# A graph layer followed by a Mamba and expert layer on 8 cores: interleaving of graph products with the block pipeline, order of the closing scan, and filler products

**Trace summary.** One profiled execution on the slowest core, in us unless ns is written; L12 is line 12 of the kernel. 1 busy time (PEld: TensorE's weight loads), 2 busy tenths in 40 slices (PEclk: granted clock), 3 DMA queues, 4 the chain that ended last, 5 costly groups with the idle time before them and its releaser, 6 DMA issues.

```text
span 328.0 us, 5317 instructions; the slowest of 8 cores (322.7 to 328.0 us)
## 1 busy us (share of the span) xinstructions
PE 284.1 (87%) x1460; PEld 244.2 (74%) x1460; DVE 213.5 (65%) x477; ACT 178.4 (54%) x333; POOL 122.7 (37%) x161
## 2 busy tenths in 40 slices
PE   0489999989999799999999999884779388999994
PEld 0368888878988687878878788673557267999994
DVE  0469999852428256394967758887677853587652
ACT  0325521212026266595958768799886734977450
POOL 1427788772010101240606142245188018842000
PEclk9999999999999999999999999979659776999999
DMA  6899999940300030302103030400400000000001
GB/s 155 225 372 327 340 350 339 342 178 12 118 0 3 0 132 1 134 1 92 41 10 124 1 132 1 134 0 1 138 1 2 0 0 3 1 2 0 2 0 37
DMA packets 6912, 30.75 MB, mean 94 GB/s; under 512 B 856, under 2 KB 1632, under 8 KB 4704
## 3 DMA queue, kind: packets, MB, share of 16 engines
q1 hardware_dynamic: 6448, 29.90, 27.3%
q10 hardware_dynamic: 432, 0.49, 0.9%
HBM read 29.86 MB, written 0.52 MB: 93 GB/s over the span
## 4 chain that ended last, share of the span: by engine, by line
PE 51%; DVE 14%; issue 13%; POOL 8%; ACT 7%; DMA 4%; DVEq 1%; POOLq 0%; SPq 0%; ACTq 0%
PE ps L64 15%; PE ps L731 15%; PE ps L828 5%; PE ps L848 5%; PE ps L711 4%; DMA xrow<-x 4%; DVE ps L1427 4%; ACT ps L1170 2%; DVE arena L1413 2%; ACT shared L1166 1%; PE ps L805 1%; PE ps L940 1%; POOL shared L545 1%; PE ps L724 1%; POOL shared L540 1%
## 5 line engine op out<-in xcount | busy, mean ns | idle before, releaser
L731 PE MATMUL ps<-zw,arena 128*128 128x256 f32 x512 | 116.9, 381 | 0.0
L731 PEld LDWEIGHTS ps<-zw,arena 128*128 128x128 f32 x512 | 95.7, 190 | 13.8 <-issue 1.7
L1427 DVE SCALAR_TENSOR_TENSOR ps<-shared,vec,ps 128x256 f32<-128x256 f32 x96 | 38.4, 484 | 19.0 <-ACT ps L1170 19.0
L1359 DVE TENSOR_REDUCE shared<-arena 128x256 f32<-128x2048 f32 x8 | 29.7, 3714 | 3.6 <-DMA arena<-adj_t 3.5
L589 POOL TENSOR_TENSOR arena<-arena,shared 128x1024 f32<-128x1024 f32 x6 | 14.1, 2357 | 46.8 <-ACT ps L1170 46.8
L64 PE MATMUL ps<-shared_parts,arena_parts 128*128 128x256 f32 x192 | 27.1, 303 | 0.7 <-DVE shared_parts L1621 0.7
L64 PEld LDWEIGHTS ps<-shared_parts,arena_parts 128*128 128x128 f32 x192 | 26.2, 211 | 0.8 <-issue 0.8
L828 PE MATMUL ps<-shared,win 128*128 128x256 f32 x112 | 25.3, 379 | 0.0
L64 PE MATMUL ps<-arena_parts,shared_parts 128*128 128x256 f32 x192 | 24.3, 283 | 0.0
L64 PEld LDWEIGHTS ps<-arena_parts,shared_parts 128*128 128x128 f32 x192 | 23.5, 192 | 0.3 <-issue 0.3
L828 PEld LDWEIGHTS ps<-shared,win 128*128 128x128 f32 x112 | 21.3, 190 | 2.9
(11 more groups left out here) (195 smaller groups left out, 502.4 us busy)
## 6 DMA issues: line engine op xcount, KB each, us to landing
arena<-adj_t SPq DMA_DIRECT2D x16, 1024.0 KB, 31.0
arena<-w SPq DMA_DIRECT2D x16, 512.0 KB, 4.2
xrow<-x SPq DMA_DIRECT2D x4, 512.0 KB, 11.2
win<-w_in SPq DMA_DIRECT2D x1, 1024.0 KB, 30.9
wout<-w_out SPq DMA_DIRECT2D x1, 512.0 KB, 28.5
shared<-gnn_wt ACTq DMA_DIRECT2D x1, 256.0 KB, 8.0
wx<-w_x SPq DMA_DIRECT2D x1, 256.0 KB, 29.2
shared<-w_dt SPq DMA_DIRECT2D x1, 256.0 KB, 27.2
```

The lines of the kernel that those rows point to most:

```text
L731: ins = pe.matmul(ps[:, GNN_BANK[k], i * D:(i + 1) * D], arena[t // TB][:, j, (t % TB) * P:(t % TB + 1) * P], zw[:, j, :], start=start, st ...
L1359: dve.tensor_reduce(colsum[:, i % 2, 0, :], arena[b][:, HEAD:NT, :].rearrange("p j l -> p l j"), AX, ALU.add).then_inc(cols_summed, 1)
L1427: ins = dve.scalar_tensor_tensor(u, stage[:, i, j:j + BL], vcol(V_CW + TAPS * i + j), u, ALU.mult, ALU.add)
```

**Starting point.**

| what | value |
|---|---|
| median of 3 runs | 328.56 us (327.0 to 329.14) |
| profiled execution, its own time | 329.58 us |
| its span, slowest core (core 1) | 328.0 us; cores 322.7 to 328.0 |
| TensorE busy | 284.1 us (87%) |
| VectorE busy | 213.5 us (65%) |
| ScalarE busy | 178.4 us (54%) |
| GpSimd busy | 122.7 us (37%) |
| share of the chain that ended last: PE, DVE, issue, POOL, ACT, DMA | 51, 14, 13, 8, 7, 4% |
| granted TensorE clock, mean of core 1 | 0.952 |

**Computes.**

```python
x = x + gnn(layernorm(x), adj)          # x: (2048, 256), adj: (2048, 2048)
x = x + ffn(layernorm(x))

def gnn(x, adj, W, b):
    a = adj + eye
    d = sum(a, axis=1) ** -0.5
    return relu((d[:, None] * a * d[None, :]) @ x @ W.T + b)

def ffn(inputs):                        # D_MODEL 256, D_IN 512, N 16, DT_RANK 32, K 4, E 8
    x1 = mamba_block(rmsnorm(inputs, w_rms1)) + inputs
    return moe(rmsnorm(x1, w_rms2)) + x1

def mamba_block(x):
    xs, res = split(x @ W_in)
    xs = silu(causal_depthwise_conv(xs, K=4) + conv_b)
    dt, Bm, Cm = split(xs @ W_x)
    delta = softplus(dt @ W_dt + b_dt); A = -exp(A_log)
    y = selective_scan(xs, delta, A, Bm, Cm, Dp)
    return (y * silu(res)) @ W_out

def selective_scan(u, delta, A, Bm, Cm, Dp):
    dA = einsum('bld,dn->bldn', delta, A)
    dBu = einsum('bld,bld,bln->bldn', delta, u, Bm)
    dA_cs = exp(reverse_cumsum(shift(dA)))
    x = cumsum(dBu * dA_cs) / (dA_cs + 1e-12)
    return einsum('bldn,bln->bld', x, Cm) + u * Dp

def moe(x):
    g = softmax(x @ W_gate)
    h = silu(einsum('bld,edh->bleh', x, W1) + b1)
    return einsum('ble,bled->bld', g, einsum('bleh,ehd->bled', h, W2) + b2)
```

**Patch.**

- In the block pipeline the 5 graph products that stood behind the transposes become 1, and the cuts of a round are `at+3, at+24, at+24, at+25` where they were `at+3, at+20, at+22, at+25`.
- GpSimd's second pooling addition of the next block moves ahead of the root of this block's rows; only the last addition stays behind it.
- The loads of `vectors` and `gnn_b` move from ScalarE's queue at the start to the main queue, behind the adjacency and ahead of the weights.
- The flag is made by a comparison on 128 partitions, a TensorE product with ones and a ScalarE copy, in place of a TensorE transpose, a VectorE maximum and a VectorE comparison.
- The scan of the late rows (`al`) goes ahead of the product of `a_own` with the gate `th0`, and the first `w_out` tile is released after the late product `al * tl`.
- `keep_clock` issues 23 products for 14 ahead of `w_out`, and 9 for 6 behind it.

```diff
@@ sync
             for b in LOADS:
                 sync.dma_start(arena[b][:, 0:HEAD, :], adj_t[b, :, 0:HEAD]).then_inc(adj_head[b], 16)
                 sync.dma_start(arena[b][:, HEAD:NT, :], adj_t[b, :, HEAD:NT]).then_inc(adj_tail[b], 16)
+            for to, of in ((vec[:, :], vectors), (gb[:, :], gnn_b.partition_broadcast(P))):
+                sync.dma_start(to, of).then_inc(early_loaded, 16)
@@ gpsimd, in pool_second
                 me.did(pool.tensor_tensor(poolsum[:, 0, :], poolsum[:, 0, :], poolsum[:, 1, :], ALU.add))
+
+            def pool_last(i):
+
                 me.wait()
                 pool.wait_ge(heads_summed, i + 1)
@@ gpsimd
             pool_second(0)
+            pool_last(0)
             for i in range(NB):
                 if i + 1 < NB:
                     pool_first(i + 1)
                 add_diagonal(i)
+                if i + 1 < NB:
+                    pool_second(i + 1)
                 root_of_rows(i)
                 if i + 1 < NB:
-                    pool_second(i + 1)
+                    pool_last(i + 1)
@@ tensor
-                cuts = [at + 3, max(at + 20, due), max(at + 22, due), max(at + 25, due)]
+                cuts = [at + 3, max(at + 24, due), max(at + 24, due), max(at + 25, due)]
@@ tensor
-            pe.matmul(ps[0:1, 1, 0:P], worst[:, :], ident[:, :], start=True, stop=True,
+            pe.matmul(ps[0:1, 1, 0:2], worst[:, :], ones[:, 0:2], start=True, stop=True,
                       skip_group_check=True).then_inc(worst_turned, 1)
 
 
             pe.wait_ge(gate_made, CI)
             pe.wait_ge(gc_made, 1)
-            keep_clock(14)
+            keep_clock(23)
             for t in range(TB):
                 pe.wait_ge(yg_made, t + 1)
                 ins = w_out(a_own, t, False, True)
             ins.then_inc(mamba_done, 1)
-            keep_clock(6)
+            keep_clock(9)
@@ scalar
             act.dma_start(w_gnn, gnn_wt).then_inc(w_gnn_loaded, 16)
-            for to, of in ((vec[:, :], vectors), (gb[:, :], gnn_b.partition_broadcast(P))):
-                act.dma_start(to, of).then_inc(early_loaded, 16)
@@ scalar, behind the tanh of th0
+            act.wait_ge(worst_turned, 1)
+            act.activation(flag[:, :], ps[0:1, 1, 0:1], ACT.Copy).then_inc(flag_made, 1)
@@ vector
-            dve.tensor_scalar(worst[:, :], worst[:, :], -1e30, None, ALU.max).then_inc(worst_made, 1)
+            limit = -3e38 if force_general else ALL_ZERO
+            dve.tensor_scalar(worst[:, :], worst[:, :], limit, None, ALU.is_gt).then_inc(worst_made, 1)
             first_state(OWN - 1)
             make_bu0(OWN)
-            dve.wait_ge(worst_turned, 1)
-            me.did(dve.tensor_reduce(worst1[:, :], ps[0:1, 1, 0:P], AX, ALU.max))
-            me.wait()
-            limit = -3e38 if force_general else ALL_ZERO
-            dve.tensor_scalar(flag[:, :], worst1[:, :], limit, None, ALU.is_gt).then_inc(flag_made, 1)
             dve.wait_ge(flag_made, 1)
             any_left = dve.value_load(flag[0:1, 0:1])
             first_state(OWN)
@@ vector
-            dve.wait_ge(th0_gated, 1)
-            me.wait(scan_end)
-            me.did(dve.tensor_tensor(a_own, a_own, th0, ALU.mult))
-            me.wait()
 
             def late_rows_and_experts(general):
-
-                dve.nop().then_inc(yg_made, 1)
@@ vector
-                me.did(dve.tensor_tensor_scan(al_flat, al_flat, bul_flat, 0.0, ALU.mult, ALU.add))
-                me.wait()
+                late_end = own_end = me.did(dve.tensor_tensor_scan(al_flat, al_flat, bul_flat, 0.0, ALU.mult, ALU.add))
+                if not general:
+                    dve.wait_ge(th0_gated, 1)
+                    own_end = me.did(dve.tensor_tensor(a_own, a_own, th0, ALU.mult))
+                me.wait(late_end)
                 dve.wait_ge(tc_made, 2)
                 me.did(dve.tensor_tensor(al_flat, al_flat, tl_flat, ALU.mult))
                 me.wait()
+                dve.nop().then_inc(yg_made, 1)
```

More of the change, by code:

```diff
@@ L279, in build_program @@
         worst = sb("worst", [P, 1])
-        worst1 = sb("worst1", [1, 1])
         flag = sb("flag", [1, 1], I32)
@@ L1679, in _ @@
             with dve.Else():
+                dve.wait_ge(th0_gated, 1)
+                me.did(dve.tensor_tensor(a_own, a_own, th0, ALU.mult))
+                me.wait()
                 gen = 0
```

**After the run.** Faster: a run takes 3.4% less time than it did.

The changed kernel takes 318.23 us (median of 4 runs) where the kernel before takes 328.85 us. The ratio is 0.966, with a 95% interval of 0.959 to 0.973: faster, and inside the predicted range of 315.5 to 324.5 us. One of the four runs (332.01 us; the others took 316.6 to 319.58 us) had a granted clock of 0.90 on the cores of one die in place of 0.94 or more, as also in some executions of the kernel before, and all ratios leave such runs out. The profiled execution took 316.88 us; its cores span 311.2 to 314.8 us where they spanned 322.7 to 328.0 us, and the mean of the eight spans fell by 11.8 us, from 325.45 to 313.66 us.

The account below looks back on a forecast made before the run. It took three stretches on the path to the end as bounds: the pipeline's transpose loop, GpSimd's first-stage chain and the closing part. Terms 4.0 + 1.5 + 0.2 + 0.9 + 2.0 + 0.4 = 9.0 us less gave 319.6 us, range 315.5 to 324.5.

Parts of the forecast that it names:

- The pipeline: Block pipeline: four products ahead of the transposes shrink the loop to 16.8 us, TensorE's 17.8 us bounds it; 4.0 us less.
- The first stage: Up to the last row sum: GpSimd's reordered additions give 1.5 us less, the moved small loads 0.2 us less.
- GpSimd's order: First stage: hides one dependency gap per round, takes a 0.7 us addition from ahead of the last row sum; 1.5 us less.
- the small loads: First stage: moving the small loads changes little; 0.2 us less.
- The flag: At the end: two small operations and their waits leave VectorE's path ahead of the own scan; 0.9 us less.
- The output projection: Output tiles: fillers reach the first, so the second runs in about 1.8 us in place of 3.75; 2.0 us less.
- The way to the other side: Output tiles: clock falls, both take 7.5 us, ending about 2 us later; with the pipeline's 4.0 us not won, 330 us.
- The forecast's other condition: Pipeline: later x projection delays the step projection, the wait only moves, 4.0 us not won; with slow output tiles, 330 us.
- The fillers behind the projection: First expert layer: three extra fillers behind the output tiles give 0.4 us less.

**Why the prediction was right.**

The changed kernel is faster by 3.4% (ratio 0.966, 0.959 to 0.973), and the forecast was 319.6 us. **The main cause is the four graph products moved ahead of the transposes.** Alone they bring the kernel to 324.0 us (ratio 0.984, 0.975 to 0.992) and take 5.24 of the 11.8 us that the mean span lost. The forecast's 9.0 us stand against 10.6 us in the median time; most of its terms came out too small, and the two of the first stage were the wrong way round. Point by point, in the forecast's order:

**The pipeline: forecast 4.0 us less, measured 5.25.** The forecast said that the rows of one block form a loop (transposes, input projection, convolution, normalised rows, transposes) of 18.59 us, that moving four products of 0.44 us from inside the loop to the stretch that hides it makes it 16.8 us, and that TensorE's own 17.8 us then bound the round. The mechanism was right: the round became 17.7 us, TensorE is busy for 95.89 of 96 us, and with only two products moved the round was 17.7 us as well, as a round takes the longer of the two. The size was off. The forecast took the gain from TensorE's idle time (4.6 us, of which 4.0 were counted). But the ends of its instructions in a profile are modelled, and that hides part of a wait: a waiting round of 18.59 us showed 17.89 us busy, and the same work fills 17.70 us now. The distances from transposes to transposes give the gain itself. On the timelines of core 1 before and core 7 after (a row of the chain can start up to 0.2 us behind its instruction), the first full round is shorter by 0.8 us (18.59 to 17.78), the next three by 0.9 us each (to 17.71), and the last one, which no longer has four products left over, by 1.75 us (19.46 to 17.71). That is 5.2 us in all, next to the 5.25 us measured in the mean.

**The first stage: forecast 1.7 us less (GpSimd's order 1.5, the small loads 0.2), measured 2.64, and the two terms were sized the wrong way round.** The last row sum of the first stage is the mark. With the two small loads alone moved it came 1.2 us earlier in the mean (69.49 for 70.67) and 2.3 us on the latest core (70.36 for 72.62); the product behind the first transposes of `x` started 1.3 us earlier (12.9 for 14.2 us), and the kernel's ratio was 0.992 (0.988 to 0.997). With GpSimd's order alone it came 0.5 us earlier (70.15), and the ratio was 1.000 (0.994 to 1.005): GpSimd's round did fall from 6.00 to 5.77 us, but on four of six cores the row sum then came 0.25 us behind VectorE's sum of the last adjacency block.

The step that failed is that the forecast priced GpSimd's chain by itself. That chain was what the last row sum waited for on all eight cores of the kernel before, but a second path ran close beside it. The slowest core before:

```profile
68.12 3.71 DVE L1359 TENSOR_REDUCE shared<-arena 128x256 f32<-128x2048 f32 x1 [2.03 <-DMA arena<-adj_t]
...
72.62 1.02 PE L724 MATMUL ps<-ones,shared 128*128 128x1 f32 x8 [0.56 <-POOL shared L545]
```

VectorE had waited 2.03 us for the adjacency and ended at 71.83 us, 0.8 us ahead of the row sum. As the row sum comes 0.25 us behind this reduction at best, an earlier GpSimd could give some 0.5 us on this core, not 1.5. On three more cores the reduction ended 0.4 to 0.7 us ahead of the row sum, on the other four 1.6 to 4.5 us. The two moves help each other: alone they gave 1.2 and 0.5 us, together 2.64. That the former add up to the forecast's 1.7 us (0.2 and 1.5) is luck. With the loads alone moved one core's row sum started at 70.06 us although its last adjacency block had been summed at 66.6 us. In the changed kernel the eight last row sums lie between 67.6 and 68.8 us, before between 68.1 and 72.6 us, and the slowest span of the two profiles fell by 13.2 us where the mean fell by 11.8. How the 2.64 us divide exactly is open: the last adjacency reduction starts at 65.1 to 66.8 us in the means of four profiles with the old loads, 64.7 with the loads alone moved and 63.4 to 63.6 in three profiles with both.

The Trainium skill (DMA: Bandwidth & Descriptors, section Specifications) gives 512 bytes as the least transfer for line rate. The two loads have rows of 788 and 1024 bytes, and by that rule their 0.23 MB would take 0.7 us, an estimate at the some 345 GB/s of the busiest slices in the profile of the kernel before. The trace has 1.3 us at `x`, so here the measurement decides; why it is more than the bytes is open.

**The flag: forecast 0.9 us less, measured 1.0.** The stretch from the last transposes to the own scan fell from 40.70 to 39.68 us, and the wait of the own scan (the scan of the core's own block) from 0.81 to 0.17 us. No run took this part by itself, but the timelines do. From the start of the product ahead of the own scan to the scan it took 2.47 us before and 1.40 us after, 1.07 us less, on every core. Before (core 1), with the flag's two operations between them:

```profile
250.62 1.22 DVE L1438 TENSOR_TENSOR shared<-arena,ps 128x1024 f32<-128x1024 f32 x1 [0.34 <-DVE shared L1447]
...
253.09 2.67 DVE L1447 TENSOR_TENSOR_SCAN win<-ps,shared 128x256 f32<-128x256 f32 x4 [0.81 <-DVE flag L1545]
```

After (core 7):

```profile
240.44 1.22 DVE L1445 TENSOR_TENSOR shared<-arena,ps 128x1024 f32<-128x1024 f32 x1 [0.34 <-DVE shared L1454]
```

The scan of the core's own block follows it at 241.84 us.

**The output projection: forecast 2.0 us less, measured 1.73**, from the own scan to the addition behind it (12.37 to 10.64 us). The forecast took the second tile's 3.75 us from core 1, where the stretch fell by 2.4 us (13.01 to 10.63); on two cores that tile took 1.97 us already, and the stretch fell by 0.6 us (11.23 to 10.63). The fillers are the condition: with the old 14 and 6 and the new order the stretch took 12.94 us, more than before, as TensorE idled 4.4 us and its granted clock fell to 0.66; the sixteen instructions took up to 6.7 us (0.42 us each, the 1.2 GHz level) in place of 3.7 (0.23 us, the 2.4 GHz level). With the new fillers and the old order it took 11.43 us. So fillers without the order gave 0.9 us, the order on top 0.8 us, and the order without the fillers cost 0.6 us (as means of one profile each; the old closing part varies from 11.7 to 12.4 us between profiles). The way to the other side that the forecast named (both tiles at the low clock, one behind the other) is what the kernel with the old fillers shows, though the tiles took 6.7 us at most in place of 7.5, and the stretch was 0.6 us longer than before in place of 2. The forecast's other condition, a later x projection that moves the wait in the pipeline, did not come: no wait is left on the chain there. The Trainium skill (TensorE: Matmul & The Clock Gate, section What's actually happening) says that the clock gate follows how busy the engine has recently been and that an idle engine has half the rate; the granted clocks here (0.66 with the gap, 1.00 without) agree.

**The fillers behind the projection: forecast 0.4 us less in the first expert layer, measured 1.2 us less there** in the mean. From the addition to the first layer it takes 7.2 us in every kernel, but the layer's first 24 instructions took 5.14 us before and take 3.92 us now, and all that follows them takes 48.7 to 49.0 us in every kernel. The size differs from core to core. Core 1 before and core 0 after:

```profile
273.32 5.46 PE L64 MATMUL ps<-shared_parts,arena_parts 128*128 128x256 f32 x24 [0.70 <-DVE shared_parts L1621]
```

```profile
262.54 3.10 PE L64 MATMUL ps<-shared_parts,arena_parts 128*128 128x256 f32 x24 [0.70 <-DVE shared_parts L1621]
```

Four cores of the changed kernel take 3.10 us, three 4.4 to 4.6 us, and the slowest of the profile (core 7) still takes 5.46 us, so the mean gained more than the slowest core. The old fillers in the changed kernel have 5.22 us in the mean, the new fillers with the old order 3.75, and four other variants with the old fillers 4.5 to 4.8, so the gain is 0.6 to 1.3 us by the kernel compared with. Core 1 of the new fillers with the old order, and core 1 of the old fillers with the new order, show the granted clock in the same window, 256 to 276 us (the number behind the last bracket: 1.00 and 0.83):

```profile
256.00:276.00 20.00, 18.24 (x142) 16.94 (x141) 12.33 (x23) 14.76 (x27) 15.49 (x7) 1.00 0.01 2
```

```profile
256.00:276.00 20.00, 17.24 (x108) 15.75 (x107) 9.35 (x27) 11.70 (x20) 14.66 (x8) 0.83 0.00 2
```

Which of the two groups of fillers does this was not tried.

Together the terms were 9.0 us for a measured 11.8 us in the mean span and 10.6 us in the median time; all had the right sign. Too small were the pipeline (by 1.2), the first stage (by 0.9) and the experts (by 0.7); the output projection was too large (by 0.3).

**What to carry to other kernels.**

Where an engine waits once in each round although it is busy for 95% of the time, follow the round as a loop: work that stands between the loop's own steps lengthens it, the same work placed in the stretch that hides the loop is free, and the round is the longer of the loop and the busiest engine's work, so the first moves bring most (two of the four products gave 4.1 of 5.2 us here). Take the size of the gain from the distance between two rounds, not from idle shares. Before you price a move on the path that ended last, look how far behind it the next path ends, on all cores: that distance is all that the move can give alone, and two changes that hit different paths help each other. A reordering that makes an engine wait longer and then work in one piece can cost more than it gives unless the engine is kept busy up to that point.

**What the runs showed of the hardware.**

- Without enough fillers, the same instructions take different times on different cores of one run: the second output tile took from 1.97 to 3.75 us on the eight cores before, and the stretch around it 11.2 to 13.0 us. With fillers up to the tiles (a gap of 0.45 to 0.60 us) all eight cores took 10.63 to 10.65 us.
- Two loads of together 0.23 MB in rows of at most 1 KB, issued beside the first large loads, delayed the start of the product behind the first transposes of `x` by 1.4 us in the mean of 32 core timelines each (14.2 for 12.8 us), and to 16.6 us on the worst core, where 13.9 us was the latest without them.
- The busy time of TensorE understates a wait: a round of 18.59 us with one wait showed 17.89 us busy (0.70 us idle), and the same instructions without the wait took 17.70 us.
